# Two ScalarE passes moved behind the transposes of the same chunk, and an integer cast moved from ScalarE to VectorE

**Profile.** The page is one execution under the profiler, slowest core; times in us unless marked ns, Lnnn a source line. Parts: engine busy times, 40 slices in busy tenths (PEclk is TensorE's granted clock), DMA queues, the critical chain, the costliest instruction groups (busy, mean ns, idle before and its releaser), DMA issues.

```text
span 2642.1 us, 30125 instructions; the slowest of 8 cores (2639.5 to 2642.1 us)
## 1 busy us (share of the span) xinstructions
PE 1417.4 (54%) x5025; PEld 590.2 (22%) x5025; DVE 980.9 (37%) x2887; ACT 877.5 (33%) x1028; POOL 298.9 (11%) x132
## 2 busy tenths in 40 slices
PE   1433433555555555565555555555555555555554
PEld 1222222222222222222222222222222222222221
DVE  4333333433333333333333333333333333333332
ACT  0111111233333333333333333333333333333331
POOL 0000000011111111111111111111111111111111
PEclk9999999966666666666666666666666666666666
DMA  1111212011110100101111111111101111111010
GB/s 34 39 36 48 48 36 60 1 32 33 32 33 32 33 32 32 33 32 33 32 33 32 32 32 33 33 33 32 32 33 32 30 24 34 28 34 28 27 32 25
DMA packets 56506, 86.68 MB, mean 33 GB/s; under 512 B 11118, under 2 KB 44014, under 8 KB 52206
## 3 DMA queue, kind: packets, MB, share of 16 engines
q1 hardware_dynamic: 56348, 84.75, 11.8%
HBM read 51.17 MB, written 33.55 MB: 32 GB/s over the span
## 4 chain that ended last, share of the span: by engine, by line
PE 33%; DVE 32%; issue 16%; ACT 13%; POOL 3%; DVEq 2%; SPq 1%; ACTq 0%; DMA 0%; POOLq 0%
PE py L710 12%; PE pb L578 5%; PE pb L539 4%; DVE x L617 3%; DVE x2tmp L616 3%; PE pb L410 3%; DVE t L450 3%; PE pb L376 3%; POOL s L797 3%; DVE st L484 3%; DVE s L687 3%; ACT xn L478 3%; PE pb L522 2%; DVEq L73 2%; DVE t L727 2%
## 5 line engine op out<-in xcount | busy, mean ns | idle before, releaser
L710 PE MATMUL py<-kq,ixqT 128*128 128x512 bf16 x2048 | 586.1, 457 | 156.9 <-DVE t L730 122.2
L797 POOL TENSOR_TENSOR s<-g,s 128x1024 f32<-128x1024 f32 x64 | 150.0, 2344 | 2322.3 <-ACT g L792 2322.3
L522 PE MATMUL pb<-eyeb,xnb 128*128 128x128 bf16 x512 | 117.5, 243 | 455.7 <-ACT xnT L526 397.5
L710 PEld LDWEIGHTS py<-kq,ixqT 128*128 128x128 bf16 x2048 | 229.0, 112 | 525.5 <-issue 361.9
L641 ACT ACTIVATE sqscr<-x 128x512 f32<-128x512 f32 x128 | 80.6, 629 | 445.9 <-DVE x L617 445.9
L561 DVE CAST r1aug<-pff 1x128 bf16<-1x128 f32 x32 | 8.9, 278 | 570.6 <-PE pff L560 570.6
L466 ACT ACTIVATE st<-nw 128x2 f32<-128x2 f32 x32 | 6.6, 205 | 640.7 <-DVE nw L465 640.7
L522 PEld LDWEIGHTS pb<-eyeb,xnb 128*128 128x128 bf16 x512 | 51.2, 100 | 531.5 <-issue 483.4
L801 POOL TENSOR_TENSOR o<-s,x 128x1024 f32<-128x1024 f32 x64 | 150.0, 2344 | 17.5 <-POOL s L797 17.5
L578 PE MATMUL pb<-xnT,wcat 128*96 128x128 bf16 x512 | 124.5, 312 | 0.7
L539 PE MATMUL pb<-eyeb,qbf 128*128 128x128 bf16 x512 | 123.1, 265 | 2.3 <-ACT ixqT L543 0.6
(11 more groups left out here) (183 smaller groups left out, 1888.9 us busy)
## 6 DMA issues: line engine op xcount, KB each, us to landing
x<-L_attn_x SPq DMA_DIRECT2D x32, 1024.0 KB, 8.1
out<-o SPq DMA_DIRECT2D x64, 512.0 KB, 3.3
xn<-L_ffn_kernel SPq DMA_DIRECT2D x128, 64.0 KB, 2.6
s<-L_ffn_kernel SPq DMA_DIRECT2D x128, 64.0 KB, 2.3
wint<-L_attn_W_in SPq DMA_DIRECT2D x16, 4.0 KB
wdnt<-L_attn_W_down SPq DMA_DIRECT2D x16, 16.0 KB
x<-L_attn_W_up SPq DMA_DIRECT2D x1, 256.0 KB
eyef<-c_eye_f SPq DMA_DIRECT2D x1, 64.0 KB
```

The source lines that it names most:

```text
L522: tlast = T(deps, lambda e, j=j, b=b, bank=bank: e.matmul(bank[:, 128 * b:128 * (b + 1)], xnb_t[:, 128 * j:128 * (j + 1)], eyeb[:], start= ...
L710: mmlast = T(deps, lambda e, j=j, qq=qq, fofs=fofs, ixb=ixb: e.matmul(py[qq][:], ixb[:, 128 * j:128 * (j + 1)], kq[:, D * j + fofs:D * j + ...
L797: sg = G([e4, rc["s1"], rc.get("tap_s")], lambda e, h=h: e.tensor_tensor(sb_[:, 1024 * h:1024 * (h + 1)], g_t[:], sb_[:, 1024 * h:1024 * ( ...
```

**Timings so far.**

| | before |
|---|---|
| time, median of 3 | 2643.63 us (2643.47 to 2644.13) |
| profiled execution: time / span of its slowest core | 2643.59 / 2642.1 us |
| PE busy | 1417.4 us (54%) |
| DVE busy | 980.9 us (37%) |
| ACT busy | 877.5 us (33%) |
| POOL busy | 298.9 us (11%) |
| chain that ended last | PE 33%, DVE 32%, issue 16%, ACT 13% |
| granted TensorE clock, whole span | 0.70 |
| granted clock, 1556 to 1564 and 1500 to 1519.5 us | 0.50 |
| granted clock, 1519.5 to 1530 (first big half) | 0.72 |
| granted clock, 1539 to 1548.5 (second big half) | 0.82 |
| 32 matmuls of L710 in the first / second big half of that chunk | 9.89 / 8.62 us |
| 16 matmuls of L539 / of L578 in the next chunk | 3.89 / 3.83 us |

**Computes.**

```python
xn = layernorm(x)                                  # 16 x 2048 tokens, d = 2048
# branch s: layernorm, rank-8 scan over the tokens, rank-32 FFN
h  = scan(decay, layernorm(xn) @ W_in + b_in)      # h_t = decay*h_{t-1} + u_t
x2 = xn + h @ W_out + b_out + layernorm(xn) * D_skip
s  = x2 + relu(layernorm(x2) @ W_down + b_down) @ W_up + b_up
# branch g: 8-bit fake quantisation, 2048 x 2048 matmul
y  = relu(fq(xn, per token) @ fq(kernel, per column) + fq(bias))
g  = silu(fq(y, per token))
out = x + s * g
# fq(v): scale = max|v|/127; round(v/scale)*scale
```

**Change tried.** The two instructions q8 and qbf leave `emit_pro(c+1)`, where they stood ahead of the output stage of chunk c on ScalarE, and stand in `emit_mid(c+1)`, behind the four evictions of xnT and ahead of the four of ixqT. The integer cast of the output stage (e2, 128x1024, twice per chunk) goes from ScalarE to VectorE. Operands, buffers and waits stay otherwise.

```diff
@@ emit_pro
             rc["inv0"] = v3
             rc["sc0"] = v4
-            dep_u8 = R[c - 1].get("qbf") if c >= 1 else p_bq2
-            rc["q8"] = S([v3, dep_u8, c_q128], lambda e, xn=xn: e.activation(u8_t[:], xn[:], AF.Identity, bias=cq128[:], scale=st[:, 11:12]))
-            dep_qbf = R[c - 1].get("t2b") if c >= 1 else KT0_FREE
-            rc["qbf"] = S([rc["q8"], dep_qbf, c_m128], lambda e: e.activation(qbf_t[:], u8_t[:], AF.Identity, bias=cm128[:], scale=1.0))
             return
@@ emit_mid
             rc["t1b"] = tlast
+            dep_u8 = R[c - 1].get("qbf") if c >= 1 else p_bq2
+            rc["q8"] = S([rc["inv0"], dep_u8, c_q128], lambda e, xn=xn: e.activation(u8_t[:], xn[:], AF.Identity, bias=cq128[:], scale=st[:, 11:12]))
+            dep_qbf = R[c - 1].get("t2b") if c >= 1 else KT0_FREE
+            rc["qbf"] = S([rc["q8"], dep_qbf, c_m128], lambda e: e.activation(qbf_t[:], u8_t[:], AF.Identity, bias=cm128[:], scale=1.0))
@@ emit_echunk
-                e2 = S([g5, e1[2 * h + 1], dep_q_free], lambda e, h=h: e.activation(
-                    qi_t[:], t1_t[:, 1024 * h:1024 * (h + 1)], AF.Identity, bias=0.0, scale=st[:, 31:32]))
+                e2 = V([g5, e1[2 * h + 1], dep_q_free], lambda e, h=h: e.tensor_scalar(
+                    qi_t[:], t1_t[:, 1024 * h:1024 * (h + 1)], st[:, 31:32], None, OP.mult))
```

**Forecast.** No engine is full; a chain crossing engines bounds each chunk, on ScalarE around the change. A 5.2 us wait less 0.9 to 1.5 gained, say 4.0 us over 32 chunks, adds 128 to 2643.6: 2772 us, range 2748 to 2794.

**Effect.** The kernel now needs 4.9% more time.

| | before | after |
|---|---|---|
| time, median of 10 runs each | 2643.88 us | 2776.02 us |
| ratio after / before | | 1.0491, 95% interval 1.0469 to 1.0512 |
| span of the profiled execution, slowest core | 2642.1 us | 2774.1 us |
| PE busy | 1417.4 us | 1410.0 us |
| DVE / ACT busy | 980.9 / 877.5 us | 1029.0 / 807.5 us |

The kernel became 132 us slower although ScalarE, on which the change acts, has 70 us less work. (The 7.4 us that TensorE seems to have less are no saving: the trace after lacks the records of 64 of the 2048 matmuls of L710.) The timeline of the kernel after, of one chunk: the rows that answer to the earlier trace rows come first, those that answer to the earlier trace rows last. Columns: start, duration, engine, line, instruction, idle before and who ended it.

A forecast was written before the change was run, and what follows sets the result against it.

The forecast's parts named there:

- What was added: TensorE before the qbf transposes: waits for rest of fourth xnT eviction 0.7, q8 2.09, qbf 2.00, handing over 0.4; 5.2 us.
- What was taken away: Front of the output stage on ScalarE: without q8 and qbf, Relu through L526 come 0.9 to 1.5 us earlier.
- The second cast of the chunk: Output stage: this cast, moved to VectorE, has the Silu and table load to hide behind.
- The bounds for the cast on VectorE: Output stage: 1024 elements take 1.14 us at the reduction's rate, 0.60 at the cast's.
- The sum: Per chunk: 5.2 minus 0.9 to 1.5 gives 3.7 to 4.3, say 4.0 us; 128 us over 32 chunks, 2772 us.
- the clock to move by some tenths either way: Granted clock: may shift the time by some tenths of a us per chunk, in either direction.
- The prediction's length of a chunk: Steady loop: one chunk takes about 64 us.
- The way to the other side: TensorE's clock rises from 0.50: L539 and L578 lose 3.8 us, first big half 1.3; near 2608 us; chance of faster 0.02.

**Why the prediction was right.**

**The main cause.** The kernel is 4.9% slower because q8 and qbf were moved on ScalarE from a stretch in which ScalarE would mostly wait anyway to one that TensorE waits for. Ahead of the transposes of qbf TensorE now stands idle for 5.1 us in every chunk (166.1 us over the span, 2.3 before). It was shown in three ways: the move alone, with the integer cast left on ScalarE, took 2783.05 us against 2643.69; with q8 put back into the prologue the wait shrank from 5.13 to 2.83 us, by q8's 2.08 and a hand-over of 0.2, and the kernel took 1.0143 times the time before, where the full change takes 1.0491 (0.8 points of that difference lie in the stretch with the first big half and not in the wait); and with 4.2 us of matmuls that don't need qbf issued on TensorE ahead of that wait, the kernel with the moved passes took 2609.88 us and the kernel before with the same order of matmuls 2617.77, so that the loss of 132 us was gone.

**What was added.** The prediction put the new wait at the rest of the fourth eviction (0.7), q8 (2.09), qbf (2.00) and 0.4 for handing over, 5.2 us in sum, because the next instruction in TensorE's order needs qbf, and the matmuls of xnT (L578), which don't need it, stand behind it. Measured 5.15: in the timeline after, 0.6 from the last transpose of xnb to the start of q8, 2.1, 2.0, and 0.2 of handing over twice. No matmul of L578 ran in the 5.13 us of idle time. The Trainium skill ("TensorE: Matmul & The Clock Gate", "Architectural detail") says that TensorE's queue can pull weight loads ahead of matmuls in flight; across this wait the trace shows none pulled ahead, the first weight load is one of L539, at 1560.85 us.

**What was taken away.** Two passes of 4.1 us left the front of the output stage, and the prediction counted only 0.9 to 1.5 us for that, since the integer cast ahead of the Relu needs the row maximum, which VectorE had ready at 1554.03 us of the timeline before, while ScalarE was in qbf until 1555.2. Measured 1.29, for the passes and the cast together. A removed instruction is worth the distance to the next thing that the chain waits for, not its length: ScalarE now idles 5.30 us there. The second cast of the chunk left ScalarE too, and that changed nothing: from the Relu to the first eviction of xnT it is 7.40 us before and 7.39 after. The second cast now runs during the table load, as the prediction had it, and the second Silu waits for POOL (1.49 us of idle time).

**The bounds for the cast on VectorE.** 1024 elements were put between 0.60 and 1.14 us, from a float-to-bf16 cast and a reduction; measured 0.75, against 1.13 on ScalarE. The Trainium skill ("VectorE: DVE Perf Modes", "The perf-mode tier table") gives `tensor_scalar` on fp32 in SBUF twice the rate of `tensor_reduce`. The trace agrees that the cast is the faster one, with an int32 output too, but at these lengths by 1.5 and not 2: 753 ns for 1024 elements, 0.74 each, against 2286 for 2048, 1.12 each.

**The sum.** 4.0 us per chunk over 32 chunks, 128 us, 2772 us; measured 4.14 per chunk and 2776.02 us. The two terms of the sum measured 5.15 and 1.29, which leaves 3.86 or 124 us; another 0.28 us per chunk, 9 us, came from small shifts elsewhere, 0.26 of them in the stretch with the first big half. The prediction had allowed for the clock to move by some tenths either way without saying which way, so that the total lies within 4 us is in part luck. The prediction's length of a chunk, about 64 us, was wrong: it is 67.3; nothing in the sum hung on it.

**The way to the other side.** The prediction's strongest case for a faster kernel was a rise of TensorE's clock, 0.50 before in the transposes and the matmuls of xnT, which would have ended near 2608 us. It did not come. Stage by stage in the kernel after (busy us of PE, PEld, DVE, ACT, POOL, then the clock, DMA share, GB/s): the output stage, the end of the xnb transposes with the new wait, the qbf transposes with the xnT matmuls, and the first big half of the chunk before.

```profile
1546.00:1553.80 7.80, 0.00 (x0) 0.02 (x1) 0.75 (x1) 6.02 (x7) 4.20 (x2) 0.50 0.00 0
1553.80:1560.80 7.00, 1.93 (x8) 0.81 (x8) 0.00 (x0) 5.27 (x5) 5.13 (x3) 0.50 0.30 119
1560.80:1571.00 10.20, 8.69 (x36) 4.49 (x36) 0.28 (x1) 2.54 (x5) 0.00 (x0) 0.50 0.46 125
```

```profile
1512.00:1521.00 9.00, 8.66 (x34) 3.52 (x35) 1.29 (x9) 2.17 (x4) 0.00 (x0) 0.86 0.01 2
```

The clock is at 1.2 GHz (0.50) from the idle stretch to the end of the transposes and reaches 2.4 GHz only within the dense big half (1.00 from 1515 to 1520 us), as before the change. The transposes take 265 ns each in both kernels, so the added wait made nothing behind it slower there.

**The two parts apart.** The prediction gave one gain for both parts of the change. The runs show that they are worth very different sums: the cast alone made the kernel faster, 2587.14 us (ratio 0.9775); together with the move it is worth 7 us (2783.05 to 2776.02), because without q8 and qbf in front ScalarE is idle when the cast is due, and what is left is the difference of the two engines' durations, 1.13 and 0.75 us, less 0.1 of handing over between them. The move for its part made the Relu 1.03 us earlier with the cast still on ScalarE, and lost 5.1 at the transposes. Of the 1.29 us that both parts gain ahead of the Relu, the cast alone brings 1.15, without the loss behind.

**What to carry to other kernels.**

Before moving work on an engine that is 33% busy, look at who waits at the old place and who at the new one: a pass is free as far as it ends before the input that its engine waits for next, and costs its full length where another engine stands behind it in program order. An engine that executes in order can be given independent work ahead of such a wait: here this took back the loss of 132 us, though 1.07 us of wait per chunk were left and the kernel with the cast alone stayed 23 us faster (2587.14 against 2609.88). When two edits open the same slack, test them one at a time: here the bundle hid a gain of 2.3% behind a loss of 5.3%.

**What the runs showed of the hardware.**

The stretch with the first big half, from the first square (L641) to L680, has the same instructions in all kernels, yet it took 19.27 us per chunk with the move alone, 19.01 before, and 18.31 with the cast alone, where the wait of TensorE for the eviction of xnT is 1.2 us shorter (358.8 us over the span against 397.5). Cut up further, with the averages of the kernel before and then of the cast alone, the part from the first matmul of L710 to L716 went from 9.34 to 8.68 us, and the rest of the stretch hardly moved (5.33 and 5.31 ahead of it, 4.34 and 4.32 behind it). The weight loads of L710 (112 ns each) show the switch by their spacing. In the kernel before, one loaded every 0.43 us until 1525.5 us, then 17 in 3.55 us:

```profile
1524.76 0.15 PEld L710 LDWEIGHTS py<-kq,ixqT 128*128 128x128 bf16 x1 [0.28 <-issue]
1525.19 0.15 PEld L710 LDWEIGHTS py<-kq,ixqT 128*128 128x128 bf16 x1 [0.28 <-issue]
1525.53 3.55 PEld L710 LDWEIGHTS py<-kq,ixqT 128*128 128x128 bf16 x17 [0.19 <-issue]
```

Its first weight load was at 1519.66 us, so the clock rose about 5.9 us into this half. From chunk to chunk that point moved between 2.5 and 6.0 us: the half of the kernel after that was shown above with 0.86 began at 1511.93 us and had its rise at 1514.5, one of the few early ones there. On average over the 32 first halves the rise came after 4.7 us in the kernel before, 5.4 in the kernel after, 3.6 with the cast alone and 3.9 to 4.0 with q8 put back (cores 0, 1 and 6). From its first matmul to L716 the first half took between 8.29 and 9.95 us in the chunks of the kernel before.

With the cast alone the second halves lost what the first halves gained. From the first to the last weight load the first halves fell from 8.80 to 8.24 us, and the second halves grew from 8.39 to 8.94; the granted clock over the span is nearly the same (0.703 and 0.705). Only the first half lies on the chain: the stretches that a longer second half could have delayed did not grow (L680 to the next xn 11.69 and 11.62, xn to L779 8.45 and 8.38). This is where the 21 us came from that the cast alone brought beyond the expected 35.

The three kernels with a shorter chunk than before (the cast alone, and each of the two kernels with the xnT matmuls ahead of the transposes of qbf) all have a shorter stretch (18.31, 18.70 and 18.81 against 19.01); but so has the one with q8 put back (18.54 to 18.58 on four cores with a granted clock of 0.700 to 0.702), whose chunk is longer (68.3 us), so the length of the chunk alone does not settle it. What sets where in the half the clock rises was not tested. The Trainium skill ("TensorE: Matmul & The Clock Gate", "What's actually happening") says that the clock is throttled by default and that activity releases the throttle; these rows agree with it, but do not show why the rise comes earlier in one kernel than in another.
